# GNN and mixture-of-experts layer: expert 6's results closed in pairs of blocks, a one-operation finite mask, and an earlier split of the last weights

### What is the reference?

```python
T = B * L                                          # 3125 tokens, D = 256, F = 1024, E = 8
C = max(1, math.ceil(CAPACITY_FACTOR * T / E))     # 489 slots for each expert
probs = jax.nn.softmax(x @ gate_w + gate_b, axis=-1)
idx = jnp.argmax(probs, axis=-1)
prb = jnp.take_along_axis(probs, idx[:, None], axis=1)[:, 0]
...
hmid = jax.nn.relu(jnp.einsum('ecd,edf->ecf', buf, w1) + b1[:, None, :])
ybuf = jnp.einsum('ecf,efd->ecd', hmid, w2) + b2[:, None, :]
y_tok = ybuf[idx, pos_g] * (prb * kept)[:, None]
y = jnp.nan_to_num(y_tok, nan=0.0, posinf=10000.0, neginf=-10000.0)
...
x = x + y                                          # the residual
```

### What was edited?

- Expert 6's blocks 0 and 1 are taken by ScalarE, ahead of expert 7's first layer. VectorE closes them as one pair, one operation after each of the `hid_lo` steps 0 to 5. Blocks 2 and 3 are still taken by VectorE after the 8 steps, and closed as a second pair.
- The mask of finite values, for all experts, is `(y * 0) == 0` in one `tensor_scalar`; it was `(y >= -FLT_MAX) * (y <= FLT_MAX)` in a `scalar_tensor_tensor`. A closing still has six operations.
- The low part of expert 7's second-layer weights is made ahead of expert 7's eight `hid_lo` steps; it stood between the fourth and the fifth.
- The exponentials of expert 6 run in expert 6's own step 5, those of expert 7 in expert 7's step 3; the probabilities of expert 6 are made ahead of the closing of expert 5.

```diff
--- before.py
+++ after.py
@@ -791,8 +791,12 @@
 
             def hidden(e):
                 for f in range(KF):
-                    if e >= 1 and f == (0 if e == NX - 1 else 2):
+                    if 1 <= e < NX - 1 and f == 2:
                         exponentials(e - 1)
+                    if e == NX - 2 and f == 5:
+                        exponentials(e)
+                    if e == NX - 1 and f == 3:
+                        exponentials(e)
                     act.wait_ge(hid_done, KF * e + f + 1)
                     if KF * e + f >= 2:
                         act.wait_ge(hid_lo_ready, KF * e + f - 1)
@@ -819,6 +823,11 @@
             act.wait_ge(scattered, 16 * NT)
             act.wait_ge(out_init, 32 * len(ROUTES))
             for e in range(NX):
+                if e == NX - 1:
+                    ready_to_take(e - 1)
+                    act.wait_ge(ffn_done, 4 * e)
+                    for j in range(2):
+                        take_result(e - 1, j)
                 hidden(e)
                 if e + 1 < NX:
                     high_rows(e + 1)
@@ -830,7 +839,6 @@
                         take_result(e - 1, j)
                 if e + 1 < NX:
                     high_part(e + 1, 1)
-            exponentials(NX - 1)
             ready_to_take(NX - 1)
             for j in range(4):
                 act.wait_ge(ffn_done, 4 * (NX - 1) + j + 1)
@@ -1587,26 +1595,43 @@
                 then(dve.tensor_scalar(yb[:, e % 2, j], result(e, j), prb[:, e % 2, j:j + 1], None, ALU.mult))
                 dve.sem_inc(y_copied, 1)
 
-            def beyond(e, j0, j1):
+            def span_of(e, j0, j1):
                 y = yb[:, e % 2, j0:j1].rearrange("p j d -> p (j d)")
-                fa, fb = fin_a[:, j0 * D:j1 * D], fin_b[:, j0 * D:j1 * D]
+                return y, fin_a[:, j0 * D:j1 * D], fin_b[:, j0 * D:j1 * D]
+
+            def not_above(e, j0, j1):
+                y, fa, fb = span_of(e, j0, j1)
                 then(dve.tensor_scalar(fa, y, FLT_MAX, None, ALU.is_le))
+
+            def side(e, j0, j1):
+                y, fa, fb = span_of(e, j0, j1)
                 then(dve.scalar_tensor_tensor(out=fb, in0=y, scalar=-FLT_MAX, in1=fa, op0=ALU.is_ge, op1=ALU.subtract))
+
+            def bound(e, j0, j1):
+                y, fa, fb = span_of(e, j0, j1)
                 then(dve.tensor_scalar(fb, fb, INFINITE, None, ALU.mult))
 
             def finite(e, j0, j1):
-                y = yb[:, e % 2, j0:j1].rearrange("p j d -> p (j d)")
-                fa, fb = fin_a[:, j0 * D:j1 * D], fin_b[:, j0 * D:j1 * D]
-                then(dve.scalar_tensor_tensor(out=fa.bitcast(I32), in0=y, scalar=-FLT_MAX, in1=fa,
-                                              op0=ALU.is_ge, op1=ALU.mult))
+                y, fa, fb = span_of(e, j0, j1)
+                then(dve.tensor_scalar(fa.bitcast(I32), y, 0.0, 0.0, ALU.mult, ALU.is_equal))
+
+            def keep_finite(e, j0, j1):
+                y, fa, fb = span_of(e, j0, j1)
                 then(dve.copy_predicated(fb, fa.bitcast(I32), y))
+
+            def add_row(e, j0, j1):
+                y, fa, fb = span_of(e, j0, j1)
                 dve.tensor_tensor(yb[:, e % 2, j0:j1], fb.rearrange("p (j d) -> p j d", d=D),
                                   tail[:, e % 2, j0:j1, RES - D:ROW - D], ALU.add).then_inc(y_ready, j1 - j0)
 
             def finish(e, j0, j1):
                 dve.wait_ge(y_copied, 4 * e + j1)
-                beyond(e, j0, j1)
+                not_above(e, j0, j1)
+                side(e, j0, j1)
+                bound(e, j0, j1)
                 finite(e, j0, j1)
+                keep_finite(e, j0, j1)
+                add_row(e, j0, j1)
             low_rows(0)
             for e in range(NX - 1):
                 for f in range(KF):
@@ -1617,28 +1642,32 @@
                         probabilities(e - 1)
                 low_rows(e + 1)
                 low_part(e + 1, 0)
+                if e == NX - 2:
+                    probabilities(e)
                 if e >= 1:
                     tokens(e - 1)
                     finish(e - 1, 0, 4)
             e = NX - 1
+            low_part(e, 1)
             for f in range(KF):
                 low_hidden(e, f)
                 if f == 0:
-                    probabilities(e - 1)
                     tokens(e - 1)
-                    dve.wait_ge(probs_ready, e)
-                    dve.wait_ge(ffn_done, 4 * e)
-                elif f == KF // 2 - 1:
-                    low_part(e, 1)
-                elif f in (1, 5):
-                    take_result(e - 1, f // 4)
-                    beyond(e - 1, f // 4, f // 4 + 1)
-                elif f in (2, 6):
-                    finite(e - 1, f // 4, f // 4 + 1)
+                    dve.wait_ge(y_copied, 4 * (e - 1) + 2)
+                    not_above(e - 1, 0, 2)
+                elif f == 1:
+                    side(e - 1, 0, 2)
+                elif f == 2:
+                    bound(e - 1, 0, 2)
+                elif f == 3:
+                    finite(e - 1, 0, 2)
+                elif f == 4:
+                    keep_finite(e - 1, 0, 2)
+                elif f == 5:
+                    add_row(e - 1, 0, 2)
             for j in range(2, 4):
                 take_result(e - 1, j)
-                beyond(e - 1, j, j + 1)
-                finite(e - 1, j, j + 1)
+            finish(e - 1, 2, 4)
             probabilities(e)
             tokens(e)
             for j in range(4):
```

### What does the profiler show before the change?

The page is one execution under the profiler, slowest core; times in us unless marked ns, Lnnn a source line. Parts: engine busy times, 40 slices in busy tenths (PEclk is TensorE's granted clock), DMA queues, the critical chain, the costliest instruction groups (busy, mean ns, idle before and its releaser), DMA issues.

```text
span 543.6 us, 8470 instructions
## 1 busy us (share of the span) xinstructions
PE 493.0 (91%) x3131; PEld 416.0 (77%) x3131; DVE 392.9 (72%) x690; ACT 302.3 (56%) x588; POOL 227.2 (42%) x182
## 2 busy tenths in 40 slices
PE   5879889999999999999899918999999999999980
PEld 3666768888888888888777815989898989989770
DVE  6788786889988889863588541518786776868784
ACT  2647675455545545543577423857658595756610
POOL 6758821789533444434047560000504043140634
PEclk9989989999999999999799558999999999999995
DMA  8700039500000000000448868512538183563300
GB/s 216 150 2 1 1 102 321 188 1 1 1 0 1 1 1 2 1 1 0 175 125 177 197 150 248 105 74 78 154 103 230 46 247 89 166 163 107 78 18 15
DMA packets 43297, 50.75 MB, mean 93 GB/s; under 512 B 11433, under 2 KB 34968, under 8 KB 43256
## 3 DMA queue, kind: packets, MB, share of 16 engines
q1 hardware_dynamic: 30536, 40.60, 26.2%
q0 software_dynamic: 12144, 9.08, 7.5%
q10 hardware_dynamic: 576, 0.52, 0.4%
HBM read 29.79 MB, written 22.23 MB: 96 GB/s over the span
## 4 chain that ended last, share of the span: by engine, by line
PE 70%; DVE 13%; ACT 5%; DMA 4%; issue 4%; POOL 1%; SPq 1%; POOLq 0%; DVEq 0%; ACTq 0%
PE PS L958 28%; PE PS L912 7%; PE PS L1140 4%; PE PS L1142 4%; PE PS L1141 4%; PE PS L1126 4%; PE PS L1128 4%; PE PS L1127 4%; PE PS L992 2%; DMA XY<-in_x 1%; PE PS L1065 1%; PE PS L892 1%; DMA R<-dispatched_rows 1%; PE PS L1049 1%; DVE w_lo L1496 1%
## 5 line engine op out<-in xcount | busy, mean ns | idle before, releaser
L958 PE MATMUL PS<-YS,A 125*125 125x512 f32 x625 | 160.1, 404 | 1.4 <-ACT A L671 1.4
L671 ACT ACTIVATE A<-PS 125x500 fp32r<-125x500 f32 (+1 forms) x175 | 90.2, 597 | 81.2 <-PE PS L912 81.0
L958 PEld LDWEIGHTS PS<-YS,A 125*125 125x125 f32 x625 | 112.4, 187 | 26.2 <-ACT A L671 1.9
L605 POOL DMA_INDIRECT out<-yb,tok_i x32 | 51.7, 1616 | 163.0 <-issue 86.2
L1565 DVE TENSOR_TENSOR hid_lo<-hid,hid_hi 128x492 fp32r<-128x492 f32 x64 | 42.7, 668 | 48.2 <-ACT hid_hi L804 48.2
L1140 PE MATMUL PS<-w_hi,hid_hi 128*123 128x256 f32 x256 | 73.3, 286 | 1.9 <-DVE hid_lo L1565 1.9
L799 ACT ACTIVATE hid<-PS,b1c 128x492 f32<-128x492 f32 x64 | 42.8, 668 | 57.1 <-PE PS L1128 48.2
L1142 PE MATMUL PS<-w_hi,hid_lo 128*123 128x256 f32 x256 | 72.0, 281 | 0.0
L1141 PE MATMUL PS<-w_lo,hid_hi 128*123 128x256 f32 x256 | 71.9, 281 | 0.0
L559 POOL TENSOR_TENSOR acc<-acc,dev 125x512 f32<-125x512 f32 x23 | 37.2, 1616 | 69.2 <-ACT dev L710 69.1
L1313 DVE TENSOR_TENSOR OHV<-vT,lane_v 128x3150 bf16<-128x3150 bf16 x25 | 64.6, 2582 | 0.0
(11 more groups left out here) (211 smaller groups left out, 861.6 us busy)
## 6 DMA issues: line engine op xcount, KB each, us to landing
raw<-in_L_ffn_w SPq DMA_DIRECT2D x16, 1024.0 KB, 7.3
dispatched_rows<-empty SPq DMA_DIRECT2D x8, 917.0 KB
tail<-dispatched_rows SPq DMA_DIRECT2D x8, 469.0 KB
R<-dispatched_rows SPq DMA_DIRECT2D x8, 448.0 KB
XY<-in_x SPq DMA_DIRECT2D x5, 560.0 KB
out<-XY SPq DMA_DIRECT2D x5, 448.0 KB
dispatched_rows<-empty SPq DMA_DIRECT2D x8, 90.1 KB
out<-yb,tok_i POOLq DMA_INDIRECT x32, 6.5
```

What stands on the lines that cost most here:

```text
L605: pool.indirect_dma_start(out=out, out_offset=bass.IndirectOffsetOnAxis(ap=tok_i[:, e % 2, j:j + 1], axis=0), in_=yb[:, e % 2, j, :], in_o ...
L671: act.activation(A[(t + 1) % 2][:, :, c[0] * CN:(c[0] + n) * CN].rearrange("p q (c w) -> p c q w", w=CN), PS[0:NP, count_bank(t, s), 0:n * ...
L958: mm = pe.matmul(o, A[(t + 1) % 2][:, q, :], YS[:, q].rearrange("p c d -> p (c d)"), start=(i == 0), stop=(i == NT - 1))
```

### How long did it take before?

| what | value |
|---|---|
| median of 3 runs | 548.18 us (541.18 to 548.97) |
| profiled execution, its own time | 545.66 us |
| profiled execution, span | 543.6 us |
| busy PE / DVE / ACT / POOL | 91% / 72% / 56% / 42% of the span |
| chain that ended last: PE / DVE / ACT / DMA | 70% / 13% / 5% / 4% |
| granted TensorE clock, mean | 0.949 |

### Faster or slower?

Faster: a run takes 1.1% less time than it did.

| what | before | after |
|---|---|---|
| median of 20 runs | 545.53 us | 538.68 us |
| ratio after / before, 95% interval | | 0.9888 (0.9864 to 0.9912) |
| span of the profiled execution | 543.6 us | 540.0 us |
| granted TensorE clock, mean | 0.949 | 0.960 |
| busy DVE | 392.9 us | 387.4 us |

What follows compares the result with a forecast made beforehand. VectorE was taken as the limit around the change, TensorE and ScalarE waiting for it. Last expert's probabilities 5.5 us earlier plus 0.5 us from its four blocks make 6 us off 548.2: 542.0 us expected, between 536.5 and 547.5.

Steps and rivals of the forecast that it cites:

- The first split: Last expert's first layer: the 2.29 us low half moves into VectorE's 1.83 us idle time; first split stays near 505.2.
- ScalarE is held up no more: Last expert's first layer: split plus pair operation fit ScalarE's 1.34 us step; eight steps end at 514.6, last split about 515.3.
- the pace of 1.34 us a step: Last expert's first layer: taken as ScalarE's own step, 503.84 to 505.18.
- The second pair's closing: VectorE after the splits and two result copies: closing expert 6's other two blocks takes half a four-block closing, 2.6 to 3.3 us.
- The probabilities of the last expert: VectorE after expert 6's closing: they begin near 520, not at 525.57, 5.5 us less.
- The last four blocks: Expert 7's own closing: each block saves about 0.14 us, 0.5 us together.
- Earlier experts: Closings before the end: their shortening lies in VectorE's idle time and gives nothing.
- The way to end slower: Expert 7's third step: exponentials wait for a tail load landing 8 us after issue; with four-block operation prices, about 549 us.
- The sum: Whole kernel: 6 us of 548.2, about 1.1%, a little more than half of the 2% bound.

### Why was the prediction right, and where its terms were off?

**The main cause.** In the last expert's first layer VectorE had more work between its eight splits (the `hid_lo` subtractions) than ScalarE and TensorE needed for eight steps, and they waited for it. Rows of the kernel before, ScalarE and then TensorE, each released by a split:

```profile
510.02 0.67 ACT L799 ACTIVATE hid<-PS,b1c 128x492 f32<-128x492 f32 x1 [0.84 <-DVE hid_lo L1565]
...
514.67 0.67 ACT L799 ACTIVATE hid<-PS,b1c 128x492 f32<-128x492 f32 x1 [1.46 <-DVE hid_lo L1565]
```

```profile
519.39 0.38 PE L1140 MATMUL PS<-w_hi,hid_hi 128*123 128x256 f32 x1 [1.24 <-DVE hid_lo L1565]
```

The change cut that work below their pace. From the first to the last split it took 16.37 - 2.89 = 13.48 us before and takes 12.28 - 2.97 = 9.31 us after (times counted from the last expert's first matmul), which is seven steps of 1.33 us, the pace of TensorE and ScalarE. That is 4.1 us of the 5.4 us by which the stretch from the last expert's first matmul to VectorE's last addition became shorter (34.37 to 29.00 us). That the other engines now set the pace was shown by taking the closing of the first pair out from between the splits: the last split came at the very same 12.28 us, and the stretch grew by 3.5 us because the closing then stood behind it.

**Which part brought how much.** In stretches of the trace, each part alone: the pairs with ScalarE's two copies and the moved exponentials and probabilities 2.19 us, the one-operation mask 1.28 us, the early low half (the low part of the last expert's second-layer weights) 0.76 us. They sum to 4.23 us, and all together bring 5.37 us. Of the 1.14 us between, 1.03 us lie ahead of the last split. We read this not as a fourth cause but as waits: each part alone runs into waits for ScalarE, at other steps, which another part then fills. The low half alone left VectorE waiting 0.87 us at the sixth split; with the other two parts in place its move is worth 1.72 us. With all parts in place, giving the two copies back to VectorE cost 1.26 us. What the moved exponentials and probabilities bring by themselves was not measured.

**The first split stays where it was.** The prediction put the low half of 2.29 us into 1.83 us of idle time and expected the first split to be no later. It starts 2.97 us behind the first matmul, 2.89 us before. That is right, but the idle time of 1.83 us was not enough for it: with the low half moved alone the first split came 0.26 us later. The rest of the room came from the mask, which makes expert 5's closing 0.54 us shorter; with the mask alone VectorE stood idle 2.36 us there (2.09 us with the pairs as well, which have expert 6's probabilities made ahead of it), and the low half holds it for 2.20 us. The prediction had said that this shorter closing gives nothing.

**ScalarE is held up no more.** Predicted: eight steps end 12.3 us behind the first matmul (514.6 less 502.3), the last split 13.0 us. Measured: 12.25 and 12.95 us. Right, but by the rows below the pace of 1.34 us a step that the prediction took for ScalarE's own is TensorE's: in the first 12.87 us TensorE is busy 12.87 us, and it begins a step every 1.34 us (rows of the kernel after). Where ScalarE catches up it needs only 1.21 us a step (rows of the run with the low half moved alone):

```profile
505.48 0.38 PE L1134 MATMUL PS<-buf_hi,w_hi 128*128 128x492 f32 x1
...
506.82 0.38 PE L1134 MATMUL PS<-buf_hi,w_hi 128*128 128x492 f32 x1
```

```profile
516.79 0.65 ACT L799 ACTIVATE hid<-PS,b1c 128x492 f32<-128x492 f32 x1
...
518.00 0.66 ACT L799 ACTIVATE hid<-PS,b1c 128x492 f32<-128x492 f32 x1
```

**The second pair's closing was taken too short.** The prediction took half of a four-block closing, 2.6 to 3.3 us. It took 4.0 us (518.26 to 522.27 us). The count was off first: the closing before has two operations of 0.69 us and four of about 1.25, and three of each only with the new mask, so half of that is 3.05 us (498.88 to 504.99 us after the change, 6.11 us in all). Halving was the larger error: an operation does not halve with its size. In the traces the `tensor_scalar` takes 0.29 us for 256 elements, 0.43 for 512 and 0.69 for 1,024, and the `scalar_tensor_tensor` 0.42, 0.69 and 1.23, so about 0.15 us of each stays whatever its size, some 0.5 us over six operations of half the size; and one operation took 0.87 us in place of 0.43. The Trainium skill, "VectorE: DVE Perf Modes", section on the TRN2 errata, says the same of the fixed part: about 150 cycles in each instruction, worked out with its 0.96 GHz clock an estimate of 0.16 us; the 0.15 us of the traces agree. The same fixed part is why closing two blocks at once is cheaper than closing each.

**The probabilities of the last expert** were to begin 5.5 us earlier and began 5.13 us earlier (23.27 to 18.14 us). The error is the pair's closing, about half of it hidden by rounding: the prediction's own terms end at 519.1 to 519.8 us, and it went on with 520.

**The last four blocks** were to save 0.5 us, and saved 0.24 us (11.10 to 10.86 us). The mask itself brings what was predicted: with the mask alone these blocks took 10.59 us, 0.51 us less. The pairs take half of it back: with the pairs alone they took 11.36 us, 0.26 us more than before. The second block's first comparison took 0.53 us after the change and 0.28 us before. In the kernel after a scatter of expert 6's second pair is being issued by GpSimd at that moment (524.99 to 526.42 us); before, GpSimd was idle there.

**Earlier experts give nothing by themselves.** From expert 6's first step to expert 7's it is 23.71 us before and 23.72 us after, although each closing of four blocks became 0.54 us shorter. Expert 5's shorter closing was not without use, though: it made the room for the low half, as said above, and with the pairs alone, and so the old mask, the exponentials waited 0.51 us for the last `tail` load (what they read, with the residual rows and token numbers), which that closing releases.

**The way to end slower**, exponentials waiting for that load, did not come about: they ran at 509.58 us without a wait, 4.57 us after the load was issued (505.01 us), where the prediction's slow case let it land 8 us after its issue. The margin was next to nothing: in the run that waited 0.51 us the load was issued 0.50 us later behind the first matmul (1.38 us, against 0.88).

**The sum.** Predicted 6 us. The stretch of the trace gives 5.4 us; the runs give 6.1 us (4.8 to 7.4 us) and cannot tell the two apart. Both terms that were off, together about 0.6 us, were too good. The forecast of 542.0 us lies 3.3 us above the measured 538.7 us chiefly because it started from 548.2 us, the median of three runs; over 20 runs the kernel before took 545.5 us.

### What carries over to other kernels?

When one engine's small jobs stand between the steps of a loop that three engines share, add up its work in one step and compare it with the others' pace: work above the pace is paid, work below it is free, so first move out what has an idle place elsewhere, then merge small operations until the rest fits. A cut that is made alone can be lost at the next wait, so parts of such a change are not judged one by one by their time; and where what comes ahead varies by microseconds from run to run, measure in the trace, from an event just ahead of the change to the end. Price an operation of half the size by its fixed part plus half of the rest, not by half.

### What did the runs show of the hardware that was not expected?

A `tensor_scalar` or cast of VectorE that starts late in GpSimd's issue of an indirect scatter lasts until that scatter has ended; one that starts in the scatter's first half microsecond keeps its usual time. `scalar_tensor_tensor` and predicated copy hardly change. In the eight traces the `tensor_scalar` and cast operations that started up to 0.51 us behind a scatter's start kept their usual time within 0.05 us. Rows of the kernel after, from the timelines of GpSimd and VectorE:

```profile
505.91 2.55 POOL L605 DMA_INDIRECT out<-yb,tok_i  x1 [17.23 <-DVE yb L1624]
...
510.50 1.71 POOL L605 DMA_INDIRECT out<-yb,tok_i  x1 [0.30 <-issue]
...
518.66 1.40 POOL L605 DMA_INDIRECT out<-yb,tok_i  x1 [0.30 <-issue]
523.28 1.40 POOL L605 DMA_INDIRECT out<-yb,tok_i  x1 [3.21 <-DVE yb L1624]
```

```profile
507.69 0.78 DVE L1587 CAST tok_i<-tail 123x4 int32<-123x4 f32 x1
...
510.85 0.42 DVE L1612 TENSOR_SCALAR fin_b<-fin_b 123x512 f32<-123x512 f32 x1
...
519.45 0.87 DVE L1612 TENSOR_SCALAR fin_b<-fin_b 123x512 f32<-123x512 f32 x1
...
523.64 0.43 DVE L1608 SCALAR_TENSOR_TENSOR fin_b<-yb,fin_a 123x256 f32<-123x256 f32 x1
524.10 0.70 DVE L1612 TENSOR_SCALAR fin_b<-fin_b 123x256 f32<-123x256 f32 x1
...
529.30 0.29 DVE L1612 TENSOR_SCALAR fin_b<-fin_b 123x256 f32<-123x256 f32 x1
```

The cast ends at 508.47, just when the first scatter does (508.46); the two stretched multiplications start 0.79 and 0.82 us behind the start of a scatter and end 0.26 and 0.12 us behind its end (520.06 and 524.68). The multiplication at 510.85 lies wholly beside a scatter too, but starts 0.35 us behind its start: it takes its usual 0.42 us, and the scatter takes 1.71 us in place of 1.40. The `scalar_tensor_tensor` at 523.64 lies wholly beside a scatter and takes its usual 0.43 us. The scatter can also be the one that is held up: the one that began inside the 2.29 us low half took 2.55 us in place of 1.40, and it did so before the change as well, where the low half stood at 511.70 and a scatter at 512.70 took 2.56 us. The Trainium skill, "SBUF — State Buffer", section "Who interferes with whom", gives a rule for this: VectorE and GpSimd share one pair of ports, which an operation in a mode that uses both pairs holds for its whole length; `tensor_scalar` and cast can enter such a mode, while a `tensor_tensor` with both inputs in SBUF takes only the shared read side. The rows agree with it for the stretched `tensor_scalar` and cast (0.87 in place of 0.43 us), and with the case of two inputs in SBUF for the low half (a scatter of 2.55 in place of 1.40 us). They do not follow from it throughout: the `scalar_tensor_tensor` has two inputs in SBUF as well and was not held up. That the ports are the cause was not tried by itself here.
